# A gated delta scan: state products in the last two phases of a super, the carried part added by an identity product on TensorE, constant products in the gaps, Gram rows loaded first, no self pairs

### What is the reference?

```python
def step(S, inp):
    q_t, k_t, v_t, a_t, b_t = inp
    sk = jnp.einsum('ndq,nq->nd', S, k_t)
    err = sk - v_t
    S = S * a_t[:, :, None] - (b_t[:, None] * err)[:, :, None] * k_t[:, None, :]
    o_t = jnp.einsum('ndq,nq->nd', S, q_t)
    return (S, o_t)
```

### What was edited?

The carried part is added inside PSUM by an identity product that opens the accumulation (`keep_z`), W is turned in its own bank `pW`, the state products of both groups run in phases 6 and 7, the constants are spread differently, the Gram rows are queued right after the keys and decays, and the pair products leave out the pairs of a step with itself, whose factor is 1. Each identity product reads the 128 partitions of `zt` and has as many columns as the add had elements.

```diff
+        PAIRS = BLK - 1
...
-        FILLS, FILLQ = (4, 4, 4, 4, 4, 4, 2, 8), (3, 3, 3, 3, 3, 3, 2, 6)
-
-        UPDATES = {6: [(0, i) for i in range(TILE)], 0: [(1, i) for i in range(TILE)]}
+        FILLS, FILLQ = (4, 0, 6, 0, 5, 4, 2, 5), (3, 0, 5, 0, 4, 4, 2, 5)
+        FILL_CROSSED, FILL_TURN, FILL_UPDATES = {1: 4, 3: 2}, 1, 1
+
+        UPDATES = {6: [(0, i) for i in range(TILE)], 7: [(1, i) for i in range(TILE)]}
...
                     load(c + 1)
+                    load_grams(c + 1)
                     load_values(c + 1)
                 if c < LAST - 1:
 
                     sp.wait_ge(t_out, al_no(c) + 1)
                     sp.dma_start(al_d[c], aT[:, :]).then_inc(al_st, 16)
-                if c < LAST:
-                    load_grams(c + 1)
-                if c < LAST - 1:
...
-                for s in range(BLK):
-                    f = Gq[u][:, :, s, :, s:]
-                    pool.tensor_tensor(f, f, Dp[:, :, :, s, s + 1:], ALU.mult).then_inc(dq_done, 1)
+                for s in range(PAIRS):
+                    f = Gq[u][:, :, s, :, s + 1:]
+                    pool.tensor_tensor(f, f, Dp[:, :, :, s, s + 2:], ALU.mult).then_inc(dq_done, 1)
...
+            def keep_z(c, g, j):
+
+                pe.wait_ge(zf[g], NB * c + j + 1)
                 if is_q(c):
                     pe.wait_ge(os_done[g], NB * nq(c) + j + 1)
                     pe.wait_ge(r_out[g], NB * nq(c) + j + 1)
-                pe.transpose(pC[g][0:CB, 0:D], W[g][:, j, :, :].rearrange("p n t -> p (n t)"), ident[:, :]).then_inc(w_mm[g], 1)
+                new = pc(g, c, j)
+                pe.matmul(new, ident[:, :], zt[g][:, 0:new.shape[1], :, SUP - new.shape[3]:], start=True, stop=False)
+
+            def turn_w(c, g, j):
+
+                pe.wait_ge(w_done[g], (NB - 1) * c + j + 1)
+                after(pe, w_out[g], (NB - 1) * c + j)
+                pe.transpose(pW[0:CB, 0:D], W[g][:, j, :, :].rearrange("p n t -> p (n t)"), ident[:, :]).then_inc(w_mm[g], 1)
...
                 pe.matmul(pC[g][:, 0:w], wS[g][:, :], X[g][:, j, :, :].rearrange("p i x -> p (i x)")[:, 0:w],
-                          start=True, stop=True).then_inc(c_mm[g], 1)
+                          start=False, stop=True).then_inc(c_mm[g], 1)
...
                     if j < NB - 1:
                         turn_w(c, g, j)
+                        keep_z(c, g, j)
                     else:
                         correct_super(c, g)
...
                     for u in updates(c, p):
+                        if u[2] % 2 == 0:
+                            stay_busy(FILL_UPDATES)
                         update(*u)
...
+                    stay_busy(FILL_CROSSED.get(p, 0))
                     if more and p in (1, 3):
                         cross_super(c, p // 2)
...
-                    dve.wait_ge(c_mm[g], m)
-                    dve.wait_ge(zf[g], m)
-                    dve.tensor_tensor(zc, zt[g][:, 0:1 + Q, :, j * BLK:], zc, ALU.add).then_inc(z_add[g], 1)
-                    dve.wait_ge(z_add[g], m)
+                    dve.wait_ge(c_mm[g], NB * c + j)
```

More of the change, by code:

```diff
@@ L783, in scan @@
         z_mm, w_mm, w_out, c_mm, u_mm = (sems(x, GR) for x in ("z_mm", "w_mm", "w_out", "c_mm", "u_mm"))
-        chain, w_done, wf_done, zf, z_add = (sems(x, GR) for x in ("chain", "w_done", "wf_done", "zf", "z_add"))
+        chain, w_done, wf_done, zf = (sems(x, GR) for x in ("chain", "w_done", "wf_done", "zf"))
         r_out = sems("r_out", GR)
@@ L968, in decays @@
                 after(pool, n_step, 12 * (c - 1) + 6)
-                after(pool, dq_done, BLK * nq(c))
+                after(pool, dq_done, PAIRS * nq(c))
                 pool.wait_ge(in_done[u], loads(c))
@@ L1019, in q_pairs @@
                 pool.wait_ge(gq_in[u], 16 * (nq(c) // 2 + 1))
-                for s in range(BLK):
-                    f = Gq[u][:, :, s, :, s:]
-                    pool.tensor_tensor(f, f, Dp[:, :, :, s, s + 1:], ALU.mult).then_inc(dq_done, 1)
+                for s in range(PAIRS):
+                    f = Gq[u][:, :, s, :, s + 1:]
+                    pool.tensor_tensor(f, f, Dp[:, :, :, s, s + 2:], ALU.mult).then_inc(dq_done, 1)
             def o_mult(c):
                 u = c % 2
-                pool.wait_ge(dq_done, BLK * nq(c + 1))
+                pool.wait_ge(dq_done, PAIRS * nq(c + 1))
+                pool.wait_ge(gq_in[u], 16 * (nq(c) // 2 + 1))
                 for lo, hi in ((0, NB),) if c < LAST else ((0, NB - 1), (NB - 1, NB)):
@@ L1148, in correct_super @@
                 turn(wf_no(c, g), tiles(WF[g], 0))
-                if is_q(c):
-                    pe.wait_ge(os_done[g], NB * nq(c + 1))
-                    pe.wait_ge(r_out[g], NB * nq(c + 1))
+                keep_z(c, g, NB - 1)
+                stay_busy(FILL_TURN)
                 pe.wait_ge(x_out, xf_no(c, g) + 1)
@@ L1155, in correct_super @@
                     last = pe.matmul(pc(g, c, NB - 1)[:, :, t * TILE:(t + 1) * TILE, :], wF[g][:, t, :], XF[g][:, t, 0:Q, :],
-                                     start=True, stop=True)
+                                     start=False, stop=(t == TG - 1))
                 last.then_inc(c_mm[g], 1)
@@ L1281, in _ @@
                         after(act, c_mm[g], NB * c + j)
-                        act.activation(wS[g][:, :], pC[g][0:CB, 0:D], ACT.Copy).then_inc(w_out[g], 1)
+                        act.activation(wS[g][:, :], pW[0:CB, 0:D], ACT.Copy).then_inc(w_out[g], 1)
                     else:
@@ L1310, in begin @@
                 if c or j:
-                    m = NB * c + j
-                    dve.wait_ge(c_mm[g], m)
-                    dve.wait_ge(zf[g], m)
-                    dve.tensor_tensor(zc, zt[g][:, 0:1 + Q, :, j * BLK:], zc, ALU.add).then_inc(z_add[g], 1)
-                    dve.wait_ge(z_add[g], m)
+                    dve.wait_ge(c_mm[g], NB * c + j)
                     src = rp
@@ L1384, in carry_super @@
                 dve.wait_ge(z_mm[g], c + 1)
-                dve.wait_ge(z_add[g], NB * c + NB - 1)
+                dve.wait_ge(c_mm[g], NB * c + NB - 1)
                 dve.tensor_tensor(zt[g][:, 0:1 + Q, :, :], zbank(g)[:, 0:1 + Q], A, ALU.mult).then_inc(zf[g], 1)
```

### What did one profiled run look like?

The page is one execution under the profiler, slowest core; times in us unless marked ns, Lnnn a source line. Parts: engine busy times, 40 slices in busy tenths (PEclk is TensorE's granted clock), DMA queues, the critical chain, the costliest instruction groups (busy, mean ns, idle before and its releaser), DMA issues. The chain is left out here.

```text
span 1247.6 us, 15776 instructions; the slowest of 8 cores (1215.1 to 1247.6 us)
## 1 busy us (share of the span) xinstructions
PE 987.9 (79%) x4311; PEld 616.3 (49%) x4311; DVE 900.9 (72%) x2347; ACT 603.6 (48%) x1547; POOL 611.7 (49%) x708
## 2 busy tenths in 40 slices
PE   1677667769999991688789888788888788759998
PEld 1222223248888880254455455455545444416484
DVE  5999989867888883387676776578878986874210
ACT  6999998546656550544444444234433442303010
POOL 0000000045555532777777666789999989631000
PEclk9877777789999996689897898677877985858999
DMA  3421221122955829334442556326353534109300
GB/s 84 167 86 68 72 89 59 42 68 88 259 165 182 225 73 241 96 100 126 141 141 91 136 144 203 122 92 210 125 188 119 203 128 152 68 1 359 134 1 17
DMA packets 117320, 157.92 MB, mean 127 GB/s; under 512 B 5760, under 2 KB 96992, under 8 KB 111856
## 3 DMA queue, kind: packets, MB, share of 16 engines
q1 hardware_dynamic: 115216, 138.55, 35.4%
q10 hardware_dynamic: 2016, 18.35, 4.5%
HBM read 129.97 MB, written 26.92 MB: 126 GB/s over the span
## 5 line engine op out<-in xcount | busy, mean ns | idle before, releaser
L1245 ACT ACTIVATE sc_X<-sc_pX,sc_mask 64x16 f32<-64x16 f32 (+4 forms) x768 | 138.6, 274 | 108.2 <-PE sc_pC L1141 104.8
L1177 PE MATMUL sc_pW<-sc_busy 128*128 128x512 bf16 x498 | 168.3, 469 | 24.0 <-DVE sc_KN L1425 24.0
L529 POOL TENSOR_TENSOR pr_wl<-ab_w,pr_wh 128x512 fp32r<-128x512 f32 x80 | 103.3, 1302 | 96.4 <-ACT pr_wh L601 96.4
L306 ACT ACTIVATE f_lev<-f_m,f_half_of,f_less 128x1024 uint16<-128x1024 int32 (+2 forms) x102 | 137.4, 1456 | 12.7 <-PE f_po L266 6.8
L257 PE MATMUL f_pgu<-f_xnT,f_lev 128*128 128x512 f32 (+1 forms) x176 | 101.6, 743 | 48.0 <-DVE f_lev L363 48.0
L1315 DVE TENSOR_TENSOR sc_pC<-sc_zt,sc_pC 128x128 f32<-128x128 f32 (+5 forms) x126 | 51.6, 409 | 115.4 <-PE sc_pC L1141 83.0
L706 DVE SCALAR_TENSOR_TENSOR pr_y<-pr_pp,pr_cw,pr_y 128x511 f32<-128x511 f32 (+1 forms) x144 | 95.0, 660 | 31.0 <-ACT pr_y L628 27.6
L513 POOL MEMSET pr_half<- 128x4 f32 x1 | 0.1, 101 | 234.5 <-POOLq L119 234.5
L576 PE MATMUL pr_pp<-pr_xh,pr_wl 128*128 128x512 f32 (+2 forms) x320 | 114.2, 357 | 0.0
L576 PE MATMUL pr_pp<-pr_xh,pr_wh 128*128 128x512 f32 (+2 forms) x320 | 111.1, 347 | 0.0
L576 PE MATMUL pr_pp<-pr_xl,pr_wh 128*128 128x512 f32 (+2 forms) x320 | 111.0, 347 | 0.0
(11 more groups left out here) (196 smaller groups left out, 2433.7 us busy)
## 6 DMA issues: line engine op xcount, KB each, us to landing
sc_Gr<-gk_d SPq DMA_DIRECT2D x64, 448.0 KB, 7.2
ab_w<-in_W ACTq DMA_DIRECT2D x14, 1280.0 KB, 6.1
sc_Gq<-gq_d SPq DMA_DIRECT2D x8, 2048.0 KB, 7.6
sc_Ab<-al_d SPq DMA_DIRECT2D x14, 1024.0 KB, 8.2
sc_b<-b_d SPq DMA_DIRECT2D x16, 512.0 KB, 5.7
f_idx<-in_idx SPq DMA_DIRECT2D x15, 512.0 KB, 4.2
ou_gu<-gu_d SPq DMA_DIRECT2D x1, 5504.0 KB, 38.5
gu_d<-f_lev SPq DMA_DIRECT2D x10, 512.0 KB, 2.9
```

The source lines that it names most:

```text
L306: act.activation(words[:, h::2], m0[u][:, 0:w], ACT.Identity, bias=half_of[:, j, 0, h:h + 1], scale=less[:, j, h:h + 1]).then_inc(cand_don ...
L529: pool.tensor_tensor(wl[h % 2][:, i, :, :], w[h % 2][:, i, :, :], wh[h % 2][:, i, :, :].bitcast(F32), ALU.subtract)\
L1177: pe.matmul(pW[:, :], busy[:, 0:P], busy[:, :], start=True, stop=True)
L1245: ins = act.activation(dst[..., n, :], src[..., n, :], ACT.Copy, scale=mask_[:, n:n + 1])
```

### What were the times without the change?

| | |
|---|---|
| median of 3 runs | 1242.33 us (1241.41 to 1258.18) |
| the profiled execution, its own time | 1249.32 us |
| its span, slowest core | 1247.6 us |
| spans of the 8 cores | 1215.1 to 1247.6 us |
| mean granted TensorE clock, core 1 | 0.844 |
| busy: PE, DVE, ACT, POOL | 987.9, 900.9, 603.6, 611.7 us |
| L1177 PE, constants 128x512 bf16, x498 | 168.3 us busy, 469 ns each |
| L1141 PE, correction from W, x192 | 68.5 us busy, 443 ns each |
| L1000 POOL, Gram rows times decays, x96 | 51.9 us busy; 72.4 us idle before it, ended by the load |

### What was expected?

Two loops were taken to pace the scan, with GpSimd's turns read in both halves and TensorE nearly full. Eight early supers gave 20 us and eight query supers 16 us, so 1242 - 36 = 1206 us, range 1178 to 1238.

### Did it help?

The edit saved 3.2% of the run time.

The changed kernel took 1202.32 us (median of 4 runs, 1198.63 to 1206.74) against 1242.5 us before. The ratio is 0.968, with a 95% interval of 0.964 to 0.972.

What follows compares the result with a forecast made beforehand.

Steps and rivals of the forecast that it cites:

- GpSimd's waits for Gram rows vanish early: First half of the scan: Gram rows queued first end GpSimd's 5.14 us wait; about 2.5 us in each of eight supers, 20 us.
- Self pairs: Query half: pair products fall from 6.38 to 5.0 us; with the wait about 2 us in each of eight supers, 16 us.
- The add traded against TensorE: Scan phases: VectorE loses 51.6 us of adds, but TensorE takes the work over as identity products, 3.5 us per super.
- TensorE nearly full, its clock low: Early turn of 31 us: TensorE has about 5 us spare, nearly used up, so GpSimd's full 5 us is not taken.
- its rival: TensorE becomes the bound at a low clock, query half loses, early half gains nothing: 1250 us; slower by over 2% given 0.06.
- State products leave phase 0: Phase 0 of each super: moving state products out releases the second group's turn earlier; no size given.

### Why the sum came out right though its terms did not

The forecast was 1206 us with a range of 1178 to 1238 us; the kernel took 1202.3 us. The main cause of the 40 us is that two things left VectorE's way: its add of the carried part went into TensorE's accumulation, and group 1's state products no longer stand in front of its turn in phase 0. Put back one by one in the changed kernel they cost 22 to 26 us and 21 to 24 us of the stretch from GpSimd's first key product to the end, of which the whole change took 42 to 46 us; by the time ratios (0.989 and 0.978 for 0.969) it is some 25 and 12 us. These two alone in the kernel before, with W turned in its own bank, gave 25.7 us of the stretch.

That the sum came within 4 us is luck. It had two terms, 20 us for Gram rows that are there when GpSimd wants them and 16 us for GpSimd's shorter query turns, and neither showed a gain when its part was taken back; the two parts that made most of the time had been given nothing.

- **GpSimd's waits for Gram rows vanish early: right, and what that is worth in sum was wrong.** The forecast said that loading the rows first frees GpSimd, capped by TensorE at 2.5 us in each of eight early supers, 20 us. The seven early turns did get 21 us shorter, but with the rows back in their old place only 9.7 us of that was lost, and the seven turns with queries got 3 to 11 us shorter. There the queries land 7.2 instead of 9.7 us after their issue, and TensorE's wait for the key product that needs them, 8.6 us in the changed kernel, is gone. The time ratio stayed at 0.969. The forecast priced the wait that ended and not the load that the new order delays.
- **Self pairs: sized right, no gain seen.** The pair products take 5.08 us, as the estimate of 5.0 us had it, and two microseconds a turn on GpSimd were to be the gain of the query half, 16 us. With the self pairs back the stretch was 678.3 us against 675.0 and 678.6 us, and the ratio 0.960 for 0.969. This step failed: much of the time saved is waited for again, as GpSimd then waits for the queries (12.6 us in 740 to 1040 us of the changed kernel and none with the self pairs back on the slowest cores; 11.9 and 8.3 us for 4.6 us by the medians of the cores). GpSimd was busy 262 of 300 us there before the change, and a busy engine with a full timeline was taken for the one that sets the pace; VectorE's waits for the correction of phase 7 stood at both ends of the query turn of 916 to 957 us that the forecast read:

```profile
916.87 0.69 DVE L1315 TENSOR_TENSOR sc_pC<-sc_zt,sc_pC 128x512 f32<-128x512 f32 x1 [3.14 <-PE sc_pC L1155]
...
959.23 0.70 DVE L1315 TENSOR_TENSOR sc_pC<-sc_zt,sc_pC 128x512 f32<-128x512 f32 x1 [3.14 <-PE sc_pC L1155]
```

- **The add traded against TensorE: wrong in both sizes.** The forecast gave the add no gain of its own, as TensorE takes the work over. An identity product takes 0.62 us and not 0.443 us, since 443 ns was the mean of one record and a correction has two. That is 4.9 us a super where the forecast had 3.5 us. Yet with the identity products run and thrown away, and the add on VectorE, the stretch was 11 to 15 us longer, and 22 to 26 us without them. So the move pays: of the add's 51.7 us some 11 to 15 us had been on VectorE's chain, the rest lay in time that is otherwise waited.
- **TensorE nearly full, its clock low: wrong.** The forecast halved GpSimd's early gain because TensorE had only 5 us spare in a turn of 31 us, and its rival was that TensorE becomes the bound at a low clock, 1250 us. TensorE took 77.6 us of identity products and some hundred more constants (593 records for 498), and its busy time stayed at 987 us, as the clock rose: in the query half from 0.80 to 0.95. Level 1.0 of these figures is 2.4 GHz and 0.5 is 1.2 GHz. With the constants as before the clock there was 0.90 and the stretch 5 to 9 us longer (by the ratio some 12 us). The Trainium skill ("Perfetto Trace Analysis", "Identifying the Most-Contended Engine") says that the matmul busy share is no good measure of how near TensorE is to its limit, and to use the share of the peak arithmetic reached and that of the weight loads. The trace agrees: 40 us of the early half showed 33.51 us of matmuls before and 37.13 us after, with weight loads of only 20.59 and 24.95 us, and more work went through in less time.
- **State products leave phase 0: the direction right, the size missing.** The forecast said in a sentence that this lets the second group's turn start earlier, and gave it nothing. With them back VectorE waited 14.2 us more for them and 12 us more for the corrections (129.5 for 117.7 us), and the stretch was 21 to 24 us longer. In the kernel before, the wait for the products themselves had been only 3.3 us.

What stays open: the costs of undoing the five parts add up to 47 to 65 us and exceed the 42 to 46 us of the whole, and the two main parts cost 43 to 50 us when taken back one by one but give 25.7 us alone, so the parts depend on each other. The changed kernel's own two profiled runs differ by 3.6 us in the stretch, so each figure carries some 4 us or more. What turning W in its own bank is worth was not measured. With the thrown-away products the stretch was 11 us shorter than without them, and the clock higher; that the clock is the reason is argued, not shown.

### What carries over to other kernels?

When several engines are over 80% busy, ask of each row which engine waited at the end of it, and read what the wait becomes when it ends: time taken off a busy engine just ahead of another wait of the same engine (here GpSimd's pair products, ahead of its wait for the queries) shows no gain. Moving a small operation from the engine with the long serial chain into an accumulation that runs anyway can pay though the receiving engine works longer: here 51.6 us of adds for 77.6 us of products. A load moved ahead in a queue can be paid for by the loads around it, so price both halves of a kernel when only one of them was waiting. A sum that comes out right says little about its terms until each part has been taken back alone.

### What had not been expected of the hardware

TensorE's useless work may pay: with the add on VectorE and 252 records of identity products whose result is overwritten, the stretch was 11 us shorter than with the add alone (689.7 for 700.8 us) at a granted clock in the query half of 0.91 for 0.87. It is one profiled run each, and the median times (1238.5 and 1238.9 us) do not show it.

A load lands later when larger ones are issued behind it: the queries' 256 KB land after 9.7 us with four Gram loads of 448 KB next in the queue and after 7.2 us without. The Trainium skill ("DMA: Bandwidth & Descriptors", "Queues, rings and completion order") says that each DMA engine consumes descriptors in ring order, but that a later one may finish its write before an earlier one. That would allow what the traces show; whether it is the reason here, no run isolates.

Some cores reached the scan near 529 us and others near 511 us in one and the same run, though the code ahead of the scan is equal in all these kernels. These 18 us are more than three of the five parts of the change are worth one by one (Gram rows, constants and self pairs), so the time of the slowest core alone could not have told them apart.
